# Sixteen moves by DMA instead of twelve moves and four copies by ScalarE, for the transposed exponentials of blocks 6 and 7

## The chip, the cores and the metric

One core of one Trainium2 chip. The metric is the device time of one execution in microseconds, the median of several runs.

## The reference, cut to what is computed

A layer of latent attention with a norm behind it, and a feed-forward layer with low-rank experts and a norm. 1024 tokens of width 512, 32 heads, causal mask.

```python
q_lat = jnp.einsum('bhsd,hdr->bhsr', q_nope, wuk)
scores = jnp.einsum('bhsr,btr->bhst', q_lat, c_kv) + jnp.einsum('bhsd,btd->bhst', q_rope, k_rope[:, 0])
scores = scores / jnp.sqrt(jnp.float32(DN + DR))
scores = jnp.where(causal, scores, jnp.finfo(scores.dtype).min)
probs = jax.nn.softmax(scores, axis=-1)
out_lat = jnp.einsum('bhst,btr->bhsr', probs, c_kv)
...
x = _layernorm(x + _L0_attn_ref(x, ...), axis=-1)
x = _layernorm(x + _L0_ffn_ref(x, ...), axis=-1)
```

The change concerns one step between `probs` and `out_lat`: the matmul with the values needs the exponentials with the keys on the partitions, so they have to be transposed.

## The kernel before, in words

The 32 heads are worked in 16 rounds g of one pair of heads. A round has 16 units u. A unit is one head of the pair (h = u % 2) and one block of 128 queries against all keys up to it: units 0 to 7 are blocks 0 to 3, units 8 to 15 are blocks 7, 6, 5, 4 (`block_of`). In each unit TensorE makes the scores (`score`, L583 to L587), VectorE masks them and finds the lower bound for the exponential (`mask_unit`, L1209), ScalarE takes the exponential (`exponentials`, L912). Scores stand in two double banks, so the scores of unit u wait for the exponential of unit u-2. Between the scores TensorE does other work, by a fixed list (`filler`): queries of the next pair (L564 to L568), attention of the pair before (`attend`, L606), its output projection (L629 to L631).

Transposing is done in two ways. Units 0 to 3 (in the last round 12 to 15 too) go through TensorE (`turn`, L598) and are put down by ScalarE or VectorE (`put_down`, L893, L1222). All others are "far": VectorE transposes within squares of 32 by 32 (`turn_far`, L1227), in place, and then whole groups of squares have to go from partitions 32a to their home at partitions 32b. There are 16 groups (a, b) for each of three batches: batch 0 is blocks 6 and 7 (tile far_sb, units 8 to 11, 128 KB a group), batch 1 blocks 4 and 5 (far_sb, units 12 to 15, 96 KB), batch 2 blocks 2 and 3 (far_first, units 4 to 7, 56 KB). The twelve groups with a != b are moved by DMAs that SyncE issues (`move_far`, L451). The four with a == b stay on their partitions and are copied by an engine into the tile turned: batch 0 by ScalarE (`keep_far`, L921: one copy behind unit 14's exponential, two behind unit 15's, one behind unit 0's of the next round), batch 1 by GpSimd (`keep_near`, L1108), batch 2 by ScalarE (`keep_first`, L928).

All order is written out by hand, an instruction list for each engine, with semaphores. SyncE's queue runs through this in each round g, from unit 13 on: batch 0 of round g, four moves, the read of the inverse row sums (L463), the other moves; then in round g+1 batch 1 of round g (the profile shows these 8 and 12 moves as one row x20); the write of the inverse (L455); the loads of the weights qw (L504) and ow (L507); a read of the inverse (L463); batch 2 (L451, far_first); the write of the inverse (L455). Batch 0 starts when VectorE has transposed unit 11, batch 1 when it has transposed unit 15, batch 2 when it has transposed unit 7. In the last round the loads for the feed-forward layer stand in this queue, the bias (L514, into swp) behind batch 1 of round 14; ScalarE waits for all of them ahead of L987.

Attention of the pair of round g-1 runs in round g in two halves. The first half (`start_attend0`) is in units 0 and 1, the second half (queries 512 to 1023, `start_attend1`) begins in unit 9 and waits for batch 0 and batch 1, moved and kept.

The queries of the next pair need a rotary step: ScalarE copies them to raw, swaps halves by four DMAs on its own queue (swp<-raw, L422, L423), GpSimd multiplies and adds (L1081, L1082, L1085), and ScalarE rounds the result (`round_query`, L867). For queries 512 to 1023 the DMAs are issued in units 13 and 14, and the rounding is in units 0 and 2 of the next round. `round_attended` is L935, `round_n` (the fused output weights, made by L615) is L931.

Of the kernel before, what the change touches and what calls it, by code (L numbers as in the profile page):

```python
# [9 lines left out]
ACT = mybir.ActivationFunctionType  # L10
# [22 lines left out]
UNITS = 2 * T  # L33
LAG = 2
NEAR, LAST_FAR = 4, 12
ST_W = 256
UNF = 16
BIG = 3.0e38
# [10 lines left out]
def far_count(pair, u):  # L49

    return (UNITS - NEAR) * pair + u - NEAR + 1
# [106 lines left out]
def build(nc, xT, xres, wq_down, wk, qw, ow, tables, ident, ident16, mask16, rank_tab, ffn_w, bias, out):  # L158
    with ExitStack() as ctx:
# [6 lines left out]
        def sem(name):  # L166
            return ctx.enter_context(nc.semaphore(name))
# [200 lines left out]
        exped = sem("exped")  # L368
        far_turned = sem("far_turned")
        far_moved = [sem(f"far_moved{n}") for n in range(3)]  # L370
        far_kept = sem("far_kept")
        near_kept = sem("near_kept")
        first_kept = sem("first_kept")
        inverted = sem("inverted")
# [51 lines left out]
        def _(sp):  # L426
# [15 lines left out]
                        sp.dma_start(keys[R - lo:2 * R - lo, 1 - c, cols].bitcast(F32),  # L442
                                     keys[lo:lo + R, c, cols].bitcast(F32)).then_inc(keys_placed[c], 16)

            def move_far(n, batch, lo=0, hi=12):

                sp.wait_ge(far_turned, far_count(n, (11, 15, 7)[batch]))
                if n >= 1:
                    sp.wait_ge(att_done, 2 * n - batch // 2)
                for a, b in [(a, b) for b in range(4) for a in range(4) if a != b][lo:hi]:  # L450
                    sp.dma_start(far_home(batch, a, b), far_group(batch, a, b)).then_inc(far_moved[batch], 16)  # L451

            def write_inverse(n, c):
# [33 lines left out]
            for g in range(PAIRS):  # L487
                if g == 0:
                    turn_first(1, 0)
                    turn_first(1, 1)  # L490
                    place_keys(1)
                if g == PAIRS - 1:
                    n = KD * D
                    sp.wait_ge(st_rot_lo, 2 * PAIRS)
                    sp.wait_ge(job_done, done_at(g - 1, "m"))
                    sp.dma_start(up_w, ffn_w[:, n + KD * HW:]).then_inc(ld_ffn, 16)
                    sp.dma_start(hr_w, ffn_w[:, n:n + KD * HW].rearrange("p (k n) -> p k n", k=KD)).then_inc(ld_ffn, 16)
                if g >= 1:
                    move_far(g - 1, 1)
                    write_inverse(g - 1, 1)  # L500
                if g + 2 < PAIRS:
                    sp.wait_ge(st_rot_lo, 2 * (g + 1) + 2)
                    sp.wait_ge(job_done, done_at(g, "m"))
                    sp.dma_start(qw_sb[:, :], qw[g + 2, :, :]).then_inc(ld_qw, 16)  # L504
                if g >= 1:
                    sp.wait_ge(job_done, done_at(g, "n"))
                    sp.dma_start(ow_sb[:, :], ow[g, :, :]).then_inc(ld_ow, 16)  # L507
                    read_inverse(g - 1, 1)
                if g == 1:
                    sp.dma_start(rank_sb[:, :, :], rank_tab.rearrange("p (i e) -> p i e", e=NE)).then_inc(ld_ffn, 16)  # L510
                if g == PAIRS - 1:
                    sp.wait_ge(rope_set, 12 * PAIRS)
                    sp.dma_start(base_w, ffn_w[:, 0:KD * D].rearrange("p (k n) -> p k n", k=KD)).then_inc(ld_ffn, 16)
                    sp.dma_start(bias_sb, bias.partition_broadcast(P).rearrange("p a s -> p (a s)")).then_inc(ld_ffn, 16)  # L514
                if g == 0:
                    sp.wait_ge(job_done, done_at(0, "v_1"))
                    sp.dma_start(y[:, :, :], xres.rearrange("(i p) d -> p i d", p=P)).then_inc(ld_y, 16)
                move_far(g, 2)
                write_inverse(g, 0)
                if g + 1 < PAIRS:  # L520
                    move_far(g, 0, 0, 4)
                    read_inverse(g, 0)
                    move_far(g, 0, 4, 12)
                else:
                    read_inverse(g, 0)
                    move_far(g, 0)
# [8 lines left out]
        def _(pe):  # L535
# [112 lines left out]

            def start_attend1(n, g):

                pe.wait_ge(far_moved[0], 12 * UNF * (n + 1))
                pe.wait_ge(far_kept, 4 * (n + 1))
                if n < PAIRS - 1:
                    pe.wait_ge(far_moved[1], 12 * UNF * (n + 1))
                    pe.wait_ge(near_kept, 4 * (n + 1))
                else:
                    pe.wait_ge(act_freed, free_at(g, "t15_0"))
                    pe.wait_ge(dve_freed, free_at(g, "t15_1"))
                pe.wait_ge(att_scaled, 2 * n + 1)

            def start_attend0(n):

                pe.wait_ge(act_freed, free_at(n, f"t{NEAR - 1}_0"))
                pe.wait_ge(far_moved[2], 12 * UNF * (n + 1))
                pe.wait_ge(first_kept, 4 * (n + 1))
                if n >= 1:
                    pe.wait_ge(att_scaled, 2 * n)
                else:
                    pe.wait_ge(raw_set, 2)
# [167 lines left out]
        def _(act):  # L837
# [56 lines left out]

            def exponentials(g, u):
                if u >= T and g >= 1:
                    act.wait_ge(far_moved[(u - T) // 4], 12 * UNF * g)
                    if u >= 12:
                        act.wait_ge(near_kept, 4 * g)
                elif u >= NEAR and g >= 1:  # L900
                    act.wait_ge(far_moved[2], 12 * UNF * g)
                elif g >= 1:
                    act.wait_ge(job_done, turned_at(g - 1, u))
                if g >= 1 and u % 8 == 0:
                    act.wait_ge(inverted, 2 * g - 1 + u // 8)
                act.wait_ge(masked, UNITS * g + u + 1)
                if far(g, u):
                    o = far_probs(u).rearrange("p b (j q) -> p j b q", q=32)
                    scores = score_ps(u).rearrange("p (j b q) -> p j b q", b=4, q=32)
                else:  # L910
                    o, scores = probs(u), score_ps(u)
                act.activation(o, scores, ACT.Exp, scale=-1.0, bias=low_col[:, u:u + 1],  # L912
                               accum_out=sum_col[:, u // 8, column(u):column(u) + 1]).then_inc(exped, 1)

            def keep_far(n, groups):

                act.wait_ge(far_turned, far_count(n, 11))
                if n >= 1:
                    act.wait_ge(att_done, 2 * n)
                for a in groups:  # L920
                    act.activation(far_home(0, a, a), far_group(0, a, a), ACT.Copy).then_inc(far_kept, 1)  # L921

            def keep_first(n, a):

# [12 lines left out]
            def extra(g, u):  # L937
# [34 lines left out]
                    turn_query(g + 1, 1, u - 13)  # L972
                if u == 13 and g + 2 < PAIRS:
                    rotary_weights(g + 2)
                if u == 14:
                    keep_far(g, (0,))
                if u == 15:
                    keep_far(g, (1, 2))
                if u == 0 and old:
                    keep_far(g - 1, (3,))  # L980
                if u == 15 and not nxt:
                    round_attended(g, 0)
                if g == PAIRS - 1 and u == 10:
# [26 lines left out]

            round_n(PAIRS - 1, PAIRS)
            put_down(PAIRS, 0)
            keep_far(PAIRS - 1, (3,))
            put_down(PAIRS, 1)

            def copy_x1(i):
# [498 lines left out]
```

## Time and profile before

| | us |
|---|---|
| median of 3 runs | 689.05 |
| lowest, highest | 685.43, 689.54 |
| profiled execution | 687.13 |
| its span, first to last instruction | 685.3 |
| TensorE busy (matmul) | 649.7 |
| VectorE busy | 545.8 |
| ScalarE busy | 468.4 |
| GpSimd busy | 435.7 |

Rounds 1 to 14 are the stretch from about 68 us to 579 us, round 15 ends at about 620 us, and the feed-forward layer follows. In timelines a row is a start in us from the span's start, a length in us, the engine (PE, DVE, ACT, POOL; with a q its sequencer, SPq for SyncE's queue), the line, the operation, out<-in, a count, and in brackets the engine's idle time before it with what ended it. The length of a DMA's row is that of its issue; its landing comes later. PEclk is the granted share of TensorE's full clock.

### The profile page before, as it was taken

To read this page: it belongs to the slowest core of one execution; us is meant where nothing else is said; L and a number is where in the kernel's file an instruction comes from. 1 tells how busy PE (TensorE), PEld (TensorE's weight loads), DVE (VectorE), ACT (ScalarE), POOL (GpSimd) and SP (SyncE) were. 2 spreads that over 40 slices of the span, in tenths; PEclk is the share of its full clock that TensorE was granted. 3 is DMA by queue.
4 is the path that set the end of the run, shared out by engine and by line. 5 is a ranking of instruction groups with operands and counts; after the bars stand their busy time and mean duration, and the time that the engine had idled before them with its cause. 6 is when DMAs were issued, how large, how long until landed. Compare 5 with 4: busy or idle time off the path is not lost.

```text
span 685.3 us, 11062 instructions
## 1 busy us (share of the span) xinstructions
PE 649.7 (95%) x3215; PEld 443.0 (65%) x3215; DVE 545.8 (80%) x1209; ACT 468.4 (68%) x1008; POOL 435.7 (64%) x390
## 2 busy tenths in 40 slices
PE   7967999999999999999999999999999999889895
PEld 3455666676767676666666666667666767555874
DVE  1578688888888888888888888888888888858765
ACT  2367768595858686867777786859585868565624
POOL 1024968777686959595959686877768695503551
PEclk9989999999999999999999999999999999999999
DMA  8436747566565747474837474756656564851003
GB/s 306 127 103 186 180 127 186 148 155 179 142 185 123 203 121 200 111 212 100 209 97 187 121 197 130 172 163 162 170 140 189 125 163 117 217 151 48 1 1 122
DMA packets 91515, 102.37 MB, mean 149 GB/s; under 512 B 13889, under 2 KB 74689, under 8 KB 91201
## 3 DMA queue, kind: packets, MB, share of 16 engines
q1 hardware_dynamic: 85696, 93.81, 51.5%
q10 hardware_dynamic: 5760, 7.87, 3.9%
q8 instruction: 26, 0.43, 0.3%
q14 instruction: 33, 0.26, 0.1%
HBM read 35.83 MB, written 2.23 MB: 56 GB/s over the span
## 4 chain that ended last, share of the span: by engine, by line
PE 64%; POOL 9%; ACT 7%; DVE 6%; DMA 5%; issue 5%; SPq 3%; ACTq 0%; POOLq 0%; DVEq 0%
PE bank_ps L606 15%; PE bank_ps L583 9%; PE bank_ps L585 7%; PE bank_ps L587 7%; DMA swp<-raw 3%; POOL swp L1081 3%; POOL raw L1085 3%; POOL raw L1082 3%; PE bank_ps L629 3%; PE bank_ps L630 2%; PE bank_ps L631 2%; PE bank_ps L723 2%; SPq L451 2%; PE bank_ps L564 2%; ACT far_sb L912 2%
## 5 line engine op out<-in xcount | busy, mean ns | idle before, releaser
L1209 DVE CUSTOM_DVE_ANT_0 bank_ps<-bank_ps,maskrow 128x128 f32<-128x128 f32 (+7 forms) x256 | 194.9, 762 | 81.2 <-PE bank_ps L587 79.8
L912 ACT ACTIVATE far_sb<-bank_ps,low_col 128x1024 f32<-128x1024 f32 (+3 forms) x128 | 121.8, 951 | 93.7 <-DVE low_col L1209 93.6
L606 PE MATMUL bank_ps<-turned,values 128*64 128x512 f32 (+3 forms) x768 | 141.9, 498 | 2.0 <-ACT turned L928 2.0
L583 PE MATMUL bank_ps<-key_hi,q_hi 128*128 128x512 f32 (+5 forms) x384 | 124.4, 378 | 12.7 <-ACT far_sb L912 4.6
L1227 DVE STREAM_TRANSPOSE far_sb<-far_sb 128x1024 f32<-128x1024 f32 (+3 forms) x124 | 127.9, 1040 | 0.5
L583 PEld LDWEIGHTS bank_ps<-key_hi,q_hi 128*128 128x128 f32 x384 | 66.9, 190 | 83.9 <-issue 54.4
L1081 POOL TENSOR_TENSOR swp<-swp,cos_sin 64x512 f32<-64x512 f32 x60 | 77.0, 1284 | 58.4 <-DMA swp<-raw 53.5
L585 PE MATMUL bank_ps<-key_lo,q_hi 128*128 128x512 f32 (+5 forms) x384 | 111.7, 345 | 0.0
L587 PE MATMUL bank_ps<-key_hi,q_lo 128*128 128x512 f32 (+5 forms) x384 | 111.1, 344 | 0.0
L1092 POOL TENSOR_TENSOR q_lo<-raw,q_hi 128x512 fp32r<-128x512 f32 x60 | 76.6, 1287 | 52.0 <-ACT q_hi L867 50.7
L606 PEld LDWEIGHTS bank_ps<-turned,values 128*64 128x64 f32 x768 | 48.4, 136 | 67.7 <-issue 61.0
L1254 DVE TENSOR_TENSOR y<-y,bank_ps 128x512 f32<-128x512 f32 x128 | 81.5, 666 | 2.3 <-PE bank_ps L631 2.3
L1085 POOL TENSOR_TENSOR raw<-raw,swp 64x512 f32<-64x512 f32 x60 | 76.4, 1273 | 4.7
L1098 POOL TENSOR_TENSOR att_lo<-att,att_hi 128x512 fp32r<-128x512 f32 x31 | 40.2, 1295 | 57.6 <-ACT att_hi L935 57.6
L1082 POOL TENSOR_TENSOR raw<-raw,cos_sin 64x512 f32<-64x512 f32 x60 | 76.7, 1278 | 0.0
L585 PEld LDWEIGHTS bank_ps<-key_lo,q_hi 128*128 128x128 f32 x384 | 71.6, 191 | 6.5 <-issue 0.2
L587 PEld LDWEIGHTS bank_ps<-key_hi,q_lo 128*128 128x128 f32 x384 | 71.6, 191 | 5.3
L921 ACT ACTIVATE turned<-far_sb 32x1024 f32<-32x1024 f32 x64 | 67.6, 1057 | 4.1 <-issue 2.8
L912 ACT ACTIVATE far_first<-bank_ps,low_col 128x384 f32<-128x384 f32 (+1 forms) x64 | 40.9, 639 | 34.8 <-DVE low_col L1209 34.7
L629 PE MATMUL bank_ps<-n_hi,att_hi 128*128 128x512 f32 x128 | 52.3, 409 | 2.1 <-ACT att_hi L935 2.1
L1108 POOL COPY turned<-far_sb 32x768 f32<-32x768 f32 x60 | 49.3, 822 | 3.6
L630 PE MATMUL bank_ps<-n_lo,att_hi 128*128 128x512 f32 x128 | 50.3, 393 | 0.0
(166 smaller groups left out, 1089.1 us busy)
## 6 DMA issues: line engine op xcount, KB each, us to landing
turned<-far_sb SPq DMA_DIRECT2D x192, 128.0 KB, 2.9
turned<-far_sb SPq DMA_DIRECT2D x180, 96.0 KB, 2.2
turned<-far_first SPq DMA_DIRECT2D x192, 56.0 KB, 2.2
qw_sb<-in_qw SPq DMA_DIRECT2D x16, 576.0 KB, 4.5
ow_sb<-in_ow SPq DMA_DIRECT2D x16, 576.0 KB, 6.0
att<-inv_rows SPq DMA_DIRECT2D x64, 128.0 KB, 3.3
swp<-raw ACTq DMA_DIRECT2D x120, 64.0 KB, 2.6
y<-in_x SPq DMA_DIRECT2D x1, 2048.0 KB, 12.2
```

Of the source, the lines that this page charges most:

```text
L583: pe.matmul(o, q_hi[:, h, qs], key_hi[:, h, keys], start=True, stop=False)
L585: pe.matmul(o, q_hi[:, h, qs], key_lo[:, h, keys], start=False, stop=False)
L587: mm = pe.matmul(o, q_lo[:, h, qs], key_hi[:, h, keys], start=False, stop=True)
L606: mm = pe.matmul(bank_ps[R * h:R * h + R, ATT_BANK, s:], values[:, j, :], turned_keys(c, h, j), start=(j == 0), stop=(j == 4 * c + 3))
L912: act.activation(o, scores, ACT.Exp, scale=-1.0, bias=low_col[:, u:u + 1], accum_out=sum_col[:, u // 8, column(u):column(u) + 1]).then_inc ...
L1081: pool.tensor_tensor(swp[rows, c, :], swp[rows, c, :], cos_sin[rows, 1, cols], ALU.mult).then_inc(rope_set, 1)
L1082: pool.tensor_tensor(raw[rows, c, h, :], raw[rows, c, h, :], cos_sin[rows, 0, cols], ALU.mult).then_inc(rope_set, 1)
L1085: pool.tensor_tensor(raw[rows, c, h, :], raw[rows, c, h, :], swp[rows, c, :], ALU.add).then_inc(rope_set, 1)
L1092: pool.tensor_tensor(q_lo[:, h, cols], raw[:, c, h, :], q_hi[:, h, cols].bitcast(F32), ALU.subtract).then_inc(q_lo_set, 1)
L1209: dve.tensor_tensor_reduce(out=o, in0=o, in1=maskrow[:, S - width(u):], scale=-SCALE, scalar=BIG, op0=ALU.add, op1=ALU.min, accum_out=low_ ...
L1227: dve.transpose(far_probs(u), far_probs(u)).then_inc(far_turned, 1)
L1254: dve.tensor_tensor(y[:, i, :], y[:, i, :], o, ALU.add).then_inc(dve_freed, 1)
```

## The change

ScalarE's four copies of batch 0 go, with their semaphore far_kept. SyncE moves all 16 groups of batch 0, those with a == b too; batches 1 and 2 are as before. `MOVES` holds the number of moves of each batch, and the waits for them count with it.

```diff
+MOVES = (16, 12, 12)
...
-            def move_far(n, batch, lo=0, hi=12):
+            def move_far(n, batch, lo=0, hi=16):
...
-                for a, b in [(a, b) for b in range(4) for a in range(4) if a != b][lo:hi]:
+                for a, b in [(a, b) for b in range(4) for a in range(4) if a != b or batch == 0][lo:hi]:
                     sp.dma_start(far_home(batch, a, b), far_group(batch, a, b)).then_inc(far_moved[batch], 16)
...
                     move_far(g, 0, 0, 4)
                     read_inverse(g, 0)
-                    move_far(g, 0, 4, 12)
+                    move_far(g, 0, 4)
...
             def start_attend1(n, g):
-                pe.wait_ge(far_moved[0], 12 * UNF * (n + 1))
-                pe.wait_ge(far_kept, 4 * (n + 1))
+                pe.wait_ge(far_moved[0], MOVES[0] * UNF * (n + 1))
...
-            def keep_far(n, groups):
-
-                act.wait_ge(far_turned, far_count(n, 11))
-                if n >= 1:
-                    act.wait_ge(att_done, 2 * n)
-                for a in groups:
-                    act.activation(far_home(0, a, a), far_group(0, a, a), ACT.Copy).then_inc(far_kept, 1)
...
-                if u == 14:
-                    keep_far(g, (0,))
-                if u == 15:
-                    keep_far(g, (1, 2))
-                if u == 0 and old:
-                    keep_far(g - 1, (3,))
```

On SyncE's queue, in a middle round, this stands before and now (far_sb 32x4x256 is batch 0, 32x4x192 batch 1, far_first batch 2; here the lines are one further down now). Before:

```order
L451 DMA turned<-far_sb 32x4x256 x4
L463 DMA att<-inv_rows 64x512 x2
L451 DMA turned<-far_sb 32x4x256 x8
L451 DMA turned<-far_sb 32x4x192 x12
L455 DMA inv_rows<-inv_row 8x128
L504 DMA qw_sb<-in_qw 128x1152
L507 DMA ow_sb<-in_ow 128x1152
L463 DMA att<-inv_rows 64x512 x2
L451 DMA turned<-far_first 32x2x224 x12
```

Now:

```order
L452 DMA turned<-far_sb 32x4x256 x4
L464 DMA att<-inv_rows 64x512 x2
L452 DMA turned<-far_sb 32x4x256 x12
L452 DMA turned<-far_sb 32x4x192 x12
L456 DMA inv_rows<-inv_row 8x128
L505 DMA qw_sb<-in_qw 128x1152
L508 DMA ow_sb<-in_ow 128x1152
L464 DMA att<-inv_rows 64x512 x2
L452 DMA turned<-far_first 32x2x224 x12
```

Four more moves stand between the read of the inverse and batch 1; nothing else changes its place.

On ScalarE's list, from unit 14 to unit 2 of the next round (L912 is an exponential, L921 a kept copy, L867 the rounding of a query, L893 a unit put down). Before:

```order
L912 ACTIVATE far_sb,sum_col<-bank_ps,low_col 128x5x4x32
L422 DMA swp<-raw 32x512
L423 DMA swp<-raw 32x512
L921 ACTIVATE turned<-far_sb 32x4x256
L912 ACTIVATE far_sb,sum_col<-bank_ps,low_col 128x5x4x32
L921 ACTIVATE turned<-far_sb 32x4x256 x2
L912 ACTIVATE probs_sb,sum_col<-bank_ps,low_col 128x128
L867 ACTIVATE q_hi<-raw 128x512
L921 ACTIVATE turned<-far_sb 32x4x256
L912 ACTIVATE probs_sb,sum_col<-bank_ps,low_col 128x128
L893 ACTIVATE turned<-bank_ps 128x4x32
```

Now:

```order
L912 ACTIVATE far_sb,sum_col<-bank_ps,low_col 128x5x4x32
L422 DMA swp<-raw 32x512
L423 DMA swp<-raw 32x512
L912 ACTIVATE far_sb,sum_col<-bank_ps,low_col 128x5x4x32
L912 ACTIVATE probs_sb,sum_col<-bank_ps,low_col 128x128
L867 ACTIVATE q_hi<-raw 128x512
L912 ACTIVATE probs_sb,sum_col<-bank_ps,low_col 128x128
L893 ACTIVATE turned<-bank_ps 128x4x32
```

The three places of L921 are gone, and the exponentials of units 15, 0 and 1 follow without them.

## Rows read from the trace of the kernel before

**Rows 1.** The page: busy us, share of the span and instructions of each engine.
```profile
PE 649.7 (95%) x3215; PEld 443.0 (65%) x3215; DVE 545.8 (80%) x1209; ACT 468.4 (68%) x1008; POOL 435.7 (64%) x390
```

**Rows 2.** Stretch, a middle round: busy PE, PEld, DVE, ACT, POOL; PEclk, DMA share, GB/s.
```profile
325.12:361.31 36.19, 36.01 (x184) 24.54 (x183) 30.76 (x68) 26.98 (x60) 27.01 (x25) 1.00 0.61 156
```

**Rows 3.** Timeline of SyncE's queue: start us, us, issues (six places).
```profile
69.14 14.50 SPq L451 DMA_DIRECT2D turned<-far_sb  x20
...
288.09 14.03 SPq L451 DMA_DIRECT2D turned<-far_sb  x20
...
324.16 13.20 SPq L451 DMA_DIRECT2D turned<-far_sb  x20
...
350.73 0.49 SPq L455 DMA_DIRECT2D inv_rows<-inv_row  x1
356.41 0.58 SPq L451 DMA_DIRECT2D turned<-far_sb  x1
...
542.10 12.98 SPq L451 DMA_DIRECT2D turned<-far_sb  x20
```

**Rows 4.** Timeline of PE: second half of attention begins (rounds 1, 7, 8, 14).
```profile
88.08 0.65 PE L606 MATMUL bank_ps<-turned,values 128*64 128x512 f32 x2
...
305.73 0.65 PE L606 MATMUL bank_ps<-turned,values 128*64 128x512 f32 x2
...
341.92 0.65 PE L606 MATMUL bank_ps<-turned,values 128*64 128x512 f32 x2
...
559.53 0.65 PE L606 MATMUL bank_ps<-turned,values 128*64 128x512 f32 x2
```

**Rows 5.** Line L921 alone: count, ns min/median/max, first and last start.
```profile
L921 ACT ACTIVATE turned<-far_sb x64: 1045/1057/1062, 68.2 to 623.1; 32x1024 f32<-32x1024 f32 x64
```

**Rows 6.** Timeline of POOL and ACT, round 8, units 1 and 2.
```profile
329.67 1.27 POOL L1085 TENSOR_TENSOR raw<-raw,swp 64x512 f32<-64x512 f32 x1
...
330.98 0.63 ACT L867 ACTIVATE q_hi<-raw 128x512 fp32r<-128x512 f32 x1 [0.47 <-POOL raw L1085]
```

**Rows 7.** Timeline of PE, round 1, unit 2.
```profile
72.71 0.39 PE L583 MATMUL bank_ps<-key_hi,q_hi 128*128 128x256 f32 x1 [1.04 <-ACT probs_sb L912]
```

**Rows 8.** Timeline of all engines in the tail, 604 to 640 us.
```profile
620.79 1.08 PE L615 MATMUL bank_ps<-ow_sb 128*64 128x512 f32 x4
...
622.06 0.58 ACT L931 ACTIVATE n_hi<-bank_ps 128x512 fp32r<-128x512 f32 x1
```

**Rows 9.** Line L451 alone (x372 moves of far_sb), and a stretch table of its moves.
```profile
L451 SPq DMA_DIRECT2D turned<-far_sb x372: 585/605/1760, 65.1 to 617.6; - x186
...
324.20:329.40 5.20, 5.20 (x37) 3.44 (x36) 4.62 (x13) 5.06 (x11) 5.04 (x5) 1.00 0.88 207
```

**Rows 10.** Line L451, last two moves of rounds 8 and 7: us to landing.
```profile
DMA to landing us min/median/max: 2.5/2.5/2.5
...
DMA to landing us min/median/max: 2.9/3.0/3.1
```

**Rows 11.** SyncE from 295.3; queue q8 in 296-298.5, in 194-196.5, whole span.
```profile
295.32 4.86 SPq L451 DMA_DIRECT2D turned<-far_sb  x6
...
q8 instruction: 1, 0.02, 3.4%
...
q8 instruction: 1, 0.02, 5.1%
...
q8 instruction: 26, 0.43, 0.3%
```

**Rows 12.** Timeline of all engines in the last round, 604 to 640 us.
```profile
604.32 1.06 ACT L987 ACTIVATE c_hi<-cos_sin 128x1024 fp32r<-128x1024 f32 x1 [2.69 <-DMA swp<-in_bias]
...
608.94 0.57 ACT L928 ACTIVATE turned<-far_first 32x448 f32<-32x448 f32 x1
...
609.77 2.61 PE L606 MATMUL bank_ps<-turned,values 128*64 128x512 f32 x8 [2.04 <-ACT turned L928]
```

**Rows 13.** Stretch table behind TensorE's wait in the last round (clock: PEclk).
```profile
610.60:613.80 3.20, 3.20 (x11) 1.79 (x8) 0.00 (x0) 0.45 (x2) 0.92 (x1) 0.50 0.57 134
```

More of the change, by code:

```diff
@@ L370, in build @@
         far_moved = [sem(f"far_moved{n}") for n in range(3)]
-        far_kept = sem("far_kept")
         near_kept = sem("near_kept")
@@ L649, in start_attend1 @@
             def start_attend1(n, g):
-                pe.wait_ge(far_moved[0], 12 * UNF * (n + 1))
-                pe.wait_ge(far_kept, 4 * (n + 1))
+                pe.wait_ge(far_moved[0], MOVES[0] * UNF * (n + 1))
                 if n < PAIRS - 1:
-                    pe.wait_ge(far_moved[1], 12 * UNF * (n + 1))
+                    pe.wait_ge(far_moved[1], MOVES[1] * UNF * (n + 1))
                     pe.wait_ge(near_kept, 4 * (n + 1))
@@ L663, in start_attend0 @@
                 pe.wait_ge(act_freed, free_at(n, f"t{NEAR - 1}_0"))
-                pe.wait_ge(far_moved[2], 12 * UNF * (n + 1))
+                pe.wait_ge(far_moved[2], MOVES[2] * UNF * (n + 1))
                 pe.wait_ge(first_kept, 4 * (n + 1))
@@ L896, in exponentials @@
                 if u >= T and g >= 1:
-                    act.wait_ge(far_moved[(u - T) // 4], 12 * UNF * g)
+                    act.wait_ge(far_moved[(u - T) // 4], MOVES[(u - T) // 4] * UNF * g)
                     if u >= 12:
@@ L900, in exponentials @@
                 elif u >= NEAR and g >= 1:
-                    act.wait_ge(far_moved[2], 12 * UNF * g)
+                    act.wait_ge(far_moved[2], MOVES[2] * UNF * g)
                 elif g >= 1:
@@ L1012, in _ @@
             put_down(PAIRS, 0)
-            keep_far(PAIRS - 1, (3,))
             put_down(PAIRS, 1)
```

## The prediction

> **What bounds the kernel now.** I read the page's busy shares first: TensorE has 95%, VectorE 80%, ScalarE 68% [rows 1]. A stretch table of one middle round, from the first matmul of L606 in round 8 to that in round 9, says more: TensorE is busy 36.01 of 36.19 us there, ScalarE 26.98 [rows 2]. So in the middle rounds the end is set by TensorE's own work, and whatever makes it wait is paid in full. SyncE's queue is not in the busy table, so I read its timeline: from 324.16 it issues 20 moves without a pause, 13.20 us, to 337.36 [rows 3]. TensorE's second half of attention (first L606 at 341.92) waits for the last of these moves [rows 4]. The reader is to see that this queue is a second long chain in every round, hidden behind TensorE by little.
>
> **What is taken away.** 64 copies of 1057 ns on ScalarE, 67.6 us in all [rows 5], 4.2 us in each of 16 rounds. How much of it lies on the path? In the middle rounds nothing. The copies stand in units 14, 15 and 0; after them, in unit 2, ScalarE still sits idle 0.47 us at L867 until GpSimd's rotary work (L1085, ends at 329.67 + 1.27 = 330.94) is done [rows 6], and GpSimd's work before that begins with the landing of swp<-raw and waits for no copy of ScalarE's. So the 4.2 us turn into idle time ahead of that same wait. Two places differ. In round 1 TensorE waits 1.04 us for an exponential that stands behind these copies [rows 7]; that is all there is to be had, and the move queue below takes it back, since it counts from a point before it. In the tail n_hi is rounded at 622.06, after att_hi and two of the copies; but it also needs the matmuls L615, which end at 620.79 + 1.08 = 621.87 [rows 8]. The gain is 622.06 - 621.87 = 0.2 us.
>
> **What is added on SyncE's queue.** Four moves of 128 KB a round, 64 in all. The trace shows no move between equal partitions; the nearest rows are the other moves of the same tile. 20 of them (8 of 128 KB, 12 of 96 KB) took 13.20 us [rows 3], 0.66 each, and the median of all 372 is 605 ns with some 40 ns between two [rows 9]. I take 0.65: 4 x 0.65 = 2.6 us. Bounds: four times the shortest issue, 0.585 [rows 9], gives 2.3; four with a slow one among them (1 us more, below) 3.6. I see nothing that would make them cheaper because they stay on their partitions: partitions don't appear in the time of an issue. The 16 DMA engines are 0.88 busy at 207 GB/s in that stretch [rows 9], so the transfers aren't far from a limit of their own either.
> The Trainium skill, page "Perfetto Trace Analysis", section "What 'DMA-bound' means", calls a queue whose track is solid with DMA slices bound by descriptor generation, not by the movement of data; the solid row of 20 moves looks like that. By the Trainium skill's page "DMA: Bandwidth & Descriptors" (Where 436 GB/s comes from) 128 KB at the fabric's 435 GB/s would take an estimated 0.3 us, 1.2 for four, and the whole sum would be some +1.5 us.
>
> **What is queued behind them.** The four stand ahead of all 12 moves of blocks 4 and 5 (the last 12 of the "x20"), then the inverse's write, the loads of qw and ow, the read of the inverse, and the moves of far_first with another write of the inverse. All these end at 350.73 + 0.49 = 351.22, and the next move, which waits for VectorE's transpose of unit 11, starts at 356.41 [rows 3]: 5.2 us are free there. So the delay is absorbed once a round and doesn't add up. What isn't covered is the wait of TensorE at the second half of attention.
>
> **The cover, round by round.** From the end of the "x20" row to TensorE's first L606 of the second half I get 88.08 - 83.64 = 4.44 us in round 1 and 559.53 - 555.08 = 4.45 in round 14 [rows 3, 4]. Of these 14 rounds nine lie between 4.4 and 5.0; five, the odd rounds 3 to 11, between 3.5 and 3.8, as 305.73 - 302.12 = 3.61 in round 7 [rows 3, 4]. A landing comes 2.5 us after its issue starts, 3.0 in round 7 [rows 10], so 1.9 (2.4) after the issue's end. Left as cover: 2.5 to 3.1 us in the nine, 1.6 to 1.9 in four of the five, 1.2 in round 7. The five have one slow issue among their moves (4.86 us for 6 where 6 x 0.65 = 3.9 is usual), at the moment of a 16 KB transfer of the instruction queue q8 [rows 11]. Its 26 transfers in 685 us are about three in two rounds, and TensorE has by far the most instructions [rows 1]; I take them to be TensorE's, tied to its place in the program, so the same five rounds will have them. Round 4 has such a transfer at 194 to 196.5, just behind its moves [rows 11]; with 2.6 us more it falls among them.
>
> **The sum.** Five rounds: 5 x 2.6 less covers of together 8.2 = 4.8. Nine rounds: together 0.3. Restart of TensorE after a wait: 0.26 us (L928 ends at 608.94 + 0.57 = 609.51, L606 starts at 609.77) [rows 12], in full for the five and the four closest of the nine, 0.2 for four others: 3.1. Round 4 with its slow issue: 1.0. Against that, the last moves now come behind the swp<-raw copies that share their time, and could land some 0.2 us sooner in nine rounds: -1.8. Together 7.4 us in rounds 1 to 14.
> The last round has a second path. ScalarE stands idle 2.69 us at L987 until the bias has landed, and soon after TensorE waits 2.04 us behind ScalarE [rows 12]. The bias is issued by SyncE behind the moves of blocks 6 and 7 and of blocks 4 and 5 of round 14, so it slides by the whole 2.6 us, and the end with it. The stall at attention in that round lies beside it and counts nothing.
> Sum: 7.4 + 2.6 - 0.2 = +9.8 us. The profiled execution took 687.13 us (span 685.3 and 1.8 around it), so 696.9. It lies 1.9 us under the median of the runs, 689.05, and inside their range; I stay with 696.9 and let the range take up the difference.
>
> **Rivals.**
> Bytes set the price. The engines' 207 GB/s at 0.88 busy [rows 9] make 235 GB/s when they are full: 4 x 131 KB / 235 = 2.2 us. The five rounds then cost 11.0 - 8.2 + 5 x 0.26 = 4.1, the nine nothing, less 5 x 0.2 for landings 3.1; the last round 2.2: +5.1 with the tail, 692.2. Against it: 96 KB and 128 KB are issued at one pace. The Trainium skill's ceiling (page "DMA: Bandwidth & Descriptors") belongs to this rival.
> Faster: ScalarE's exponentials are what TensorE waits for. Place: the starts of rounds, where short exponentials stand behind the copies, as in round 1 [rows 7]. If I have the releasers wrong, each of 14 rounds gains up to the 0.18 us that TensorE idles in it [rows 2], 2.5 together, round 1 the 1.04, the last round and tail up to half of the 2.04 [rows 12]: -4.6, 682.5. It decides only if the four moves cost less than the smallest cover, 1.2 us. For it speaks that TensorE and ScalarE do wait for each other's turn there; against it the 0.47 us that ScalarE idles after the copies.
> The clock. After the wait of 2.04 us TensorE's granted clock stood at 0.50 (1.2 instead of 2.4 GHz) for the stretch 610.6 to 613.8 [rows 13]. My stalls are 0.9 to 1.7 us in six rounds. If each were followed by such 3.2 us at half clock, 1.6 us more each: +9.6, 706.5. Against it: they are shorter, and full work stands on both sides of them.
>
> **How the numbers follow.** Chances: forecast 0.74, bytes 0.12, faster 0.04, clock 0.10. The forecast's own range is 692 (2.3 us for four moves, landings 0.4 sooner, no new slow issue) to 702 (3.6 us in every third round). 8 in 10 reach from 690 to 703, with the runs' own spread of 2 us to either side. About 1% is what a measurement of this kernel can tell from no change; 1% above the median is 695.9. The forecast case lies above it in three of four, the clock wholly: slower 0.66. Within 1%: bytes, the low end of the forecast, most of the faster rival: 0.31. Faster: 0.03.
>
> **What would show it.** Right: TensorE idle at the first L606 of the second half, ended by a DMA turned<-far_sb, 0.8 us or more in the odd rounds 3 to 11 and in round 4, about 0.2 in most others; SyncE's row of 24 instead of 20 moves at 15.6 to 16.7 us; the bias 2.6 us later in the last round; ScalarE idle more, at L867 above all. Wrong: a "x24" row under 14.5 us, no idle time before L606, or ScalarE's copies missed on the chain in the middle rounds. If the queue reaches its wait for unit 11's transpose late, the cost piles up and the time passes 703.

## The result, and the profile after

The changed kernel took 694.9 us (median of 4 runs, 691.92 to 699.96), the kernel before beside it 687.24 (684.62 to 689.54): ratio 1.0125, 95% interval 1.0084 to 1.0166. A second set gave 696.91 (690.49 to 698.63) against 688.04, ratio 1.0108 (1.0072 to 1.0143). So it is slower by 1.1 to 1.25%, some 7 to 9 us; forecast were 9.8, with a time of 696.9 and a range of 690 to 703. The profiled execution is the fastest of the first four: 691.92, span 690.1, so only 4.8 over the profiled one of before. The readings below come from it. A second profile, of a slower execution (697.20) of the same kernel, stands beside it where the two differ.

The page of the changed kernel, busy time and two of its groups (it answers to [rows 1]):

```profile
PE 651.3 (94%) x3215; PEld 444.3 (64%) x3215; DVE 546.6 (79%) x1209; ACT 404.5 (59%) x944; POOL 436.1 (63%) x390
...
L912 ACT ACTIVATE far_sb<-bank_ps,low_col 128x1024 f32<-128x1024 f32 (+3 forms) x128 | 122.3, 955 | 114.1 <-DVE low_col L1194 114.1
...
L867 ACT ACTIVATE q_hi<-raw 128x512 fp32r<-128x512 f32 x64 | 40.4, 631 | 22.4 <-POOL raw L1070 19.4
```

ScalarE is busy 63.9 us less than before, and idles instead, ahead of its exponentials (before: 93.7 us) and of the rounding of queries (before: 9.2 us for the same wait on GpSimd). TensorE, VectorE and GpSimd are as busy as before (649.7, 545.8 and 435.7 us there).

SyncE's queue in round 8, the tight round 11, and the free stretch behind (answers to [rows 3]):

```profile
319.82 2.54 SPq L452 DMA_DIRECT2D turned<-far_sb  x4
322.46 1.19 SPq L464 DMA_DIRECT2D att<-inv_rows  x2
323.75 15.97 SPq L452 DMA_DIRECT2D turned<-far_sb  x24
...
350.81 0.48 SPq L456 DMA_DIRECT2D inv_rows<-inv_row  x1
355.96 2.53 SPq L452 DMA_DIRECT2D turned<-far_sb  x4
...
432.78 17.17 SPq L452 DMA_DIRECT2D turned<-far_sb  x24
```

24 moves stand where 20 stood: 15.97 us instead of 13.20, so 2.77 for four, 0.69 each. Behind them the queue is idle from 351.29 to 355.96, 4.7 of the 5.2 us are still free, so the delay dies out within the round. Forecast were 15.6 to 16.7 us; round 11's row is 1.2 us longer than round 8's for the same count.

TensorE at the second half of attention (answers to [rows 4]), in rounds 8, 11 and 15:

```profile
341.47 0.65 PE L607 MATMUL bank_ps<-turned,values 128*64 128x512 f32 x2
...
451.63 0.65 PE L607 MATMUL bank_ps<-turned,values 128*64 128x512 f32 x2 [1.27 <-issue]
...
598.43 0.65 PE L607 MATMUL bank_ps<-turned,values 128*64 128x512 f32 x2 [1.15 <-issue]
```

The last moves of rounds 8 and 11, their time to landing:

```profile
L452 SPq DMA_DIRECT2D turned<-far_sb x1: 608/608/608, 339.1 to 339.1; - x1
...
DMA to landing us min/median/max: 2.2/2.2/2.2
...
L452 SPq DMA_DIRECT2D turned<-far_sb x2: 609/610/612, 448.7 to 449.3; - x2
```

The one of round 8 lands at 339.1 + 2.2 = 341.3, 0.17 us before TensorE begins there: the cover of 2.8 us is all but eaten, and nothing is paid. The one of round 11 (also 2.2) lands at 449.33 + 2.2 = 451.5 and TensorE starts 0.09 behind it: the wait that the profile puts down to "issue" is for this landing. Such waits of TensorE, read off all rounds: 0.56 in round 1, 0.57 in 5, 0.32 in 9, 1.27 in 11, 0.28 in 13, together 3.0, and 1.15 in round 15. The others have none. In the second profile of the same kernel they are 0.56, 0.56, 1.78, 1.17, 0.90, 0.82, 1.41, 0.54, 0.88 (rounds 1, 5 to 11, 13), together 8.6, and 1.92 in round 15.

In round 11 the queue q8 had a transfer among the moves. Stretch 435.5 to 438 of the changed kernel, DMA queues:

```profile
q1 hardware_dynamic: 408, 0.37, 64.1%
q8 instruction: 1, 0.02, 4.1%
```

The last round, ScalarE, then TensorE (answers to [rows 12]):

```profile
607.93 1.06 ACT L973 ACTIVATE c_hi<-cos_sin 128x1024 fp32r<-128x1024 f32 x1 [3.16 <-DMA swp<-in_bias]
608.90 0.99 ACT L912 ACTIVATE far_sb<-bank_ps,low_col 128x896 f32<-128x896 f32 x1
```

```profile
610.03 0.61 PE L584 MATMUL bank_ps<-key_hi,q_hi 128*128 128x384 f32 x2 [1.41 <-ACT far_sb L912]
...
613.39 3.20 PE L607 MATMUL bank_ps<-turned,values 128*64 128x512 f32 x8 [2.03 <-ACT turned L920]
```

ScalarE's wait for the bias grew by 0.47 us and TensorE's at 613.39 not at all (2.04 before). The wait of TensorE that does follow the late loads is the one at 610.03, 1.41 us, for the exponential that ScalarE takes right behind them (2.39 in the second profile). In the kernel before it was:

```profile
606.41 0.61 PE L583 MATMUL bank_ps<-key_hi,q_hi 128*128 128x384 f32 x2 [0.92 <-ACT far_sb L912]
```

Where the 4.8 us between the two profiled executions lie, from the start of the attention of each round: ahead of round 1 -0.5, rounds 1 to 14 +1.7, round 15 +2.4 (30.86 to 33.22), the tail +1.2. In the second profile rounds 1 to 14 are 7.6 us longer than before, round 15 3.4.

### The profile page after: what moved, and what is told of

The parts are those of the page before. It is cut to its first block, busy times and chain, and to the rows that moved or that the text cites. A ratio compares the mean times of both kernels' runs of the same rounds, so it can differ in the third digit from the quotient of the medians.

```text
span 690.1 us, 11017 instructions
## 1 busy us (share of the span) xinstructions
PE 651.3 (94%) x3215; PEld 444.3 (64%) x3215; DVE 546.6 (79%) x1209; ACT 404.5 (59%) x944; POOL 436.1 (63%) x390
## 4 chain that ended last, share of the span: by engine, by line
PE 73%; DVE 6%; POOL 6%; issue 4%; ACT 4%; DMA 4%; SPq 3%; ACTq 0%; POOLq 0%; DVEq 0%
PE bank_ps L607 16%; PE bank_ps L584 10%; PE bank_ps L586 8%; PE bank_ps L588 8%; PE bank_ps L630 4%; PE bank_ps L631 3%; PE bank_ps L632 3%; SPq L452 3%; PE bank_ps L723 2%; PE bank_ps L565 2%; POOL raw L1070 2%; POOL swp L1066 2%; DMA swp<-raw 2%; POOL raw L1067 2%; PE bank_ps L599 2%
## 5 line engine op out<-in xcount | busy, mean ns | idle before, releaser
L912 ACT ACTIVATE far_sb<-bank_ps,low_col 128x1024 f32<-128x1024 f32 (+3 forms) x128 | 122.3, 955 | 114.1 <-DVE low_col L1194 114.1
L1070 POOL TENSOR_TENSOR raw<-raw,swp 64x512 f32<-64x512 f32 x60 | 76.4, 1274 | 4.7
L912 ACT ACTIVATE far_first<-bank_ps,low_col 128x384 f32<-128x384 f32 (+1 forms) x64 | 41.0, 640 | 34.8 <-DVE low_col L1194 34.8
L867 ACT ACTIVATE q_hi<-raw 128x512 fp32r<-128x512 f32 x64 | 40.4, 631 | 22.4 <-POOL raw L1070 19.4
```

The costliest lines, as they stand in the source:

```text
L1070: pool.tensor_tensor(raw[rows, c, h, :], raw[rows, c, h, :], swp[rows, c, :], ALU.add).then_inc(rope_set, 1)
```

## The experiments

All times are medians; the kernel before ran beside each set (688.04, 686.78 and 688.01 in the three sets), and ratios are to it.

**The changed kernel once more**, with a profile of its own.

> The changed kernel itself, for a narrower interval. Queue theory (SyncE issues four more moves of 0.65 us a round; TensorE waits for the last of them, and the bias comes late): +5 to +10 us against before. Transfer theory (the bytes on the DMA engines cost, not the issues): the same here; the other runs tell the two apart.

Measured: 696.91, ratio 1.0108. The stalls of its profile are listed above. Round 6, which has no stall in the other profile, waits 1.78 us here. SyncE's last two moves of round 6, the DMA queues from 265.5 to 268, and TensorE:

```profile
L452 SPq DMA_DIRECT2D turned<-far_sb x2: 601/607/613, 264.7 to 265.4; - x2
...
DMA to landing us min/median/max: 2.2/3.2/4.1
```

```profile
q8 instruction: 1, 0.02, 3.4%
...
turned<-far_sb SPq DMA_DIRECT2D x1, 96.0 KB, 4.1
```

```profile
269.53 1.94 PE L607 MATMUL bank_ps<-turned,values 128*64 128x512 f32 x8 [1.78 <-issue]
```

The issues are on time, but the last move lands 4.1 us after its start instead of 2.2, with a q8 transfer at 266.7, just behind it. In the first profile rounds 6, 8 and 10 have no such transfer near their moves, here they have one at 266.7, 341.2 and 414.9. Each profile has 26 of these transfers, always in the same rounds: in rounds 1 to 14 each odd round gets one near its start and one some 25 us later, behind its moves, and each even round gets one, 16.3 to 20.8 us after the start of its attention in the first profile and 14.5 to 20.8 in the second. The last landing of a round without delay comes some 16.6 us after that start, so the transfer of an even round is clear of the moves in some executions and not in others. What shifts it isn't shown. With it shift the rounds that stall: 3.0 + 1.15 us of stalls went with an execution of 691.92, 8.6 + 1.92 with one of 697.20. That would account for the spread of this kernel's runs over some 8 us; only these executions of it have a profile.

**Half of the change.** Two of the four kept groups by DMA, two by ScalarE.

```diff
-for a, b in [... if a != b][lo:hi]:
+for a, b in [... if a != b or (batch == 0 and a < 2)][lo:hi]:
...
-pe.wait_ge(far_kept, 4 * (n + 1))
+pe.wait_ge(far_kept, 2 * (n + 1))
...
```

> Two of the four groups that stay on their partitions go by DMA, two stay with ScalarE. Queue theory: 1.3 us a round, which the cover hides in rounds 1 to 14 (no idle time of TensorE at the second half of attention over 0.2 us); the bias 1.3 us later in the last round: +1 to +2 us against before. A theory by which each move costs in proportion: half of the changed kernel's loss, +3 to +4 us.

Measured: 689.36, ratio 1.001 (0.9985 to 1.0034). SyncE's row in round 8:

```profile
322.37 14.58 SPq L451 DMA_DIRECT2D turned<-far_sb  x22
```

Two moves add 1.38 us (14.58 against 13.20); the cover, 1.6 us and more in rounds 1 to 14 but for one (1.1), holds that in the main. Not wholly: TensorE waits 0.68 us in round 12, 0.56 in 14 and 1.22 in 15, where no wait over 0.2 was expected in rounds 1 to 14; in rounds 12 and 14 a q8 transfer stands just behind the last move, which lands 3.5 us after its issue's end. Half of the moves cost 0.1%, less than 0.4% by the interval, and all of them 1.1 to 1.25%. So the cost isn't in proportion to the moves: it begins where the cover ends.

**The same four moves from another queue.** ScalarE issues them about where it copied (two behind unit 15's exponential, two behind unit 0's), so the same bytes go, and SyncE's queue is as before.

```diff
-act.activation(far_home(0, a, a), far_group(0, a, a), ACT.Copy).then_inc(far_kept, 1)
+act.dma_start(far_home(0, a, a), far_group(0, a, a)).then_inc(far_kept, 16)
...
```

> All sixteen groups go by DMA, but the four that stay on their partitions are issued on ScalarE's own queue, where the copies stood. The DMA engines carry the same bytes as in the changed kernel. Queue theory: SyncE's row is 20 moves in 13.2 us again, TensorE doesn't wait at the second half of attention, the bias comes as before: within 2 us of before. Transfer theory: the moves on SyncE's queue land later all the same, as slow as the changed kernel, +5 to +10 us.

Measured: 687.09, ratio 0.9985 (0.9963 to 1.0008). Round 8, SyncE and TensorE:

```profile
319.49 2.54 SPq L453 DMA_DIRECT2D turned<-far_sb  x4
...
323.44 13.37 SPq L453 DMA_DIRECT2D turned<-far_sb  x20
```

```profile
341.18 0.65 PE L608 MATMUL bank_ps<-turned,values 128*64 128x512 f32 x2
```

TensorE has no wait at the second half of attention in rounds 1 to 14 (0.79 us in round 15). The whole loss is gone with all bytes still moved. So it is the place in SyncE's queue that costs. The bytes do show: from the first issue of batch 0 to the last landing it takes 339.69 - 319.49 = 20.20 us in round 8, against 339.09 - 320.22 = 18.87 before and 341.30 - 319.82 = 21.48 in the changed kernel.

**Each added move in two halves**: eight issues for the same bytes.

```diff
+if a == b:
+    for x in (0, 2):
+        sp.dma_start(far_home(batch, a, b)[:, x:x + 2, :], far_group(batch, a, b)[:, x:x + 2, :]
+                     ).then_inc(far_moved[batch], 16)
...
```

> The changed kernel with each of the four added moves cut in two of half the columns: eight issues a round in place of four, the same bytes. Queue theory: 4 x 0.6 = 2.4 us more a round, with no cover left, in rounds 1 to 14 and in the last round: 15 x 2.4 = +36 us against the changed kernel, about 731 us. Transfer theory: no different from the changed kernel, 695 us.

Measured: 750.54 (748.77 to 755.82), ratio 1.0914 (1.0872 to 1.0956), 20 us more than expected. SyncE, TensorE and a stretch table (us, busy PE, PEld, DVE, ACT, POOL, PEclk, DMA share, GB/s) of one middle round:

```profile
349.21 1.93 SPq L457 DMA_DIRECT2D turned<-far_sb  x3
...
353.21 1.27 SPq L454 DMA_DIRECT2D turned<-far_sb  x2
354.52 2.54 SPq L457 DMA_DIRECT2D turned<-far_sb  x4
```

```profile
372.82 0.65 PE L612 MATMUL bank_ps<-turned,values 128*64 128x512 f32 x2 [3.59 <-issue]
```

```profile
353.00:372.80 19.80, 16.24 (x86) 11.36 (x85) 16.79 (x41) 12.27 (x33) 18.69 (x18) 1.00 0.69 165
372.90:376.60 3.70, 3.70 (x10) 1.24 (x11) 0.00 (x0) 0.00 (x0) 1.81 (x2) 0.56 0.92 319
```

Two halves (L454) take 1.27 us, two whole moves (4 in 2.54) the same 1.27: an issue of 64 KB costs what one of 128 KB costs. The stalls are longer than the 2.4 us that the four added issues make. They are 2.5 us in rounds 4 and 6, the only ones of rounds 1 to 14 without a q8 transfer near the moves, and 3.3 to 4.0 in the twelve others. The round comes to some 40.9 us instead of 36.1: 3.5 are the stall, and the other 1.3 go with the clock. Right behind the wait of 3.59 us the granted clock is 0.56 in that stretch, that is at the lower of its two levels (1.2 GHz) for most of it. This happens in 13 of rounds 1 to 14, in all but round 4.

**The read of the inverse ahead of batch 0.** The two DMAs of the read stand before the first move instead of behind the fourth, so the moves run through.

```diff
-move_far(g, 0, 0, 4)
-read_inverse(g, 0)
-move_far(g, 0, 4)
...
+read_inverse(g, 0)
+move_far(g, 0)
```

> The changed kernel with one difference in SyncE's queue: the read of the inverse (two issues, 1.3 us with its pause) stands ahead of the moves of blocks 6 and 7, in the 5 us in which the queue waits anyway, not among them. Queue theory: 1.3 us of cover come back in every round: the waits of TensorE in rounds 1 to 14 of the changed kernel (0.3 to 1.3 us) go, the bias comes 1.3 us earlier: 3 to 5 us faster than the changed kernel, still 1 to 2 us slower than before by the last round. If the stalls came from elsewhere: no different from the changed kernel.

Measured: 688.26, ratio 1.0023 (1.0002 to 1.0044).

```profile
318.36 18.49 SPq L452 DMA_DIRECT2D turned<-far_sb  x28
```

All 28 moves are out at 318.36 + 18.49 = 336.85, 18.5 us after the first, where the changed kernel needs 19.9. A step of 1.4 us, without any change to what moves, takes back nearly all of the 7 to 9 us, more than the 3 to 5 that were expected: that is how steep the edge of the cover is. What stalls are left in its profile are 0.35 us in round 14 and 0.41 in 15.

**The bias alone.** The roundings at L987 (L973) wait for one semaphore that the bias too counts on, though they read only the base weights. With a semaphore of its own for the bias they can start earlier. Tried on the kernel before, on the changed one, and on the changed one with the read ahead.

```diff
-sp.dma_start(bias_sb, ...).then_inc(ld_ffn, 16)
+sp.dma_start(bias_sb, ...).then_inc(ld_bias, 16)
...
-act.wait_ge(ld_ffn, 5 * UNF)
+act.wait_ge(ld_ffn, 4 * UNF)
...
```

> The kernel before, with the bias of the feed-forward layer counted by a semaphore of its own, so that ScalarE's L987 waits for the other four loads only and GpSimd waits for the bias much later. In the trace of before the base weights landed at 601.4 and the bias at 604.3. If the last round is set by the bias: 2.5 to 3 us faster than before. If something else ends the wait there: within 0.5 us.

> The changed kernel with the same edit. ScalarE then waits for the base weights, which come 2.6 us late too. Queue theory: 2 to 3 us faster than the changed kernel, and as much slower than before_bias as the changed kernel is than before, 5 to 9 us, less some 1 us that the cover in the last round takes. If the late bias is the whole loss: equal to before_bias.

> Changed kernel with both edits (read of the inverse ahead, bias counted apart). Queue theory: no stall in the middle rounds, the base weights in time: within 1 us of before_bias and 2 to 3 us faster than before. If ScalarE's relief were worth anything, it would show here: faster than before_bias by more than 1 us.

Measured: before with it 685.70, ratio 0.9981 (0.9959 to 1.0004), where 2.5 to 3 us were expected; changed with it 696.09, 1.0145 (1.0105 to 1.0185); with the read ahead too 687.48, 1.0009 (0.9985 to 1.0033). ScalarE in the changed kernel with it:

```profile
615.47 1.06 ACT L974 ACTIVATE c_hi<-cos_sin 128x1024 fp32r<-128x1024 f32 x1 [3.15 <-DMA cos_sin<-in_ffn]
```

The base weights land only 0.8 us before the bias here, so the same wait has another name, and 1.2 us before it (601.03 and 602.21) in the kernel before, not the 2.9 that the expectation counted on. So the bias could not be parted from the loads as a whole; the roundings three units later, below, do that. The third kernel tells something else: with the queue and the bias both relieved, the 64 copies less on ScalarE bring nothing (687.48 against 685.70).

**Issues without bytes.** The kernel before, with five DMAs of 4 KB to a spare tensor on SyncE's queue, behind the moves of batch 0 and ahead of batch 1; nothing reads them.

```diff
+sp.wait_ge(spared, 5 * UNF * g)
+for x in range(5):
+    sp.dma_start(spare[x, :, :], id32[0:8, :]).then_inc(spared, 16)
```

> The kernel before, its copies on ScalarE kept, with five issues of 4 KB (8 partitions to a spare row in HBM, nobody waits for them but the next round) on SyncE's queue behind the moves of blocks 6 and 7: 5 x 0.53 = 2.6 us of issues, almost no bytes. If issues alone cost what the changed kernel pays: the last move lands as late as there (21.4 us after the first of its stretch), stalls of 0.5 to 1.8 us in about half of the rounds, +6 to +9 us against before. If the bytes of the added moves are a part of it, as the late landings in the run with ScalarE's queue suggest (20.2 us with the bytes and without the issues, 18.9 before): about 20.9 us, smaller stalls, +2 to +5 us.

Measured: 693.23 (691.42 to 693.83), ratio 1.0078 (1.0052 to 1.0103).

```profile
185.23 2.03 SPq L531 DMA_DIRECT2D spare<-id  x5
187.36 7.89 SPq L453 DMA_DIRECT2D turned<-far_sb  x12
```

They took 2.03 us, 0.41 each instead of the 0.53 that was expected, so it is a delay of 2.1 us, not 2.6. It costs 5.2 us, most of the loss, with almost no bytes. In round 4 the last landing is at 196.82, 20.9 us after the first issue (175.96). That is the number of the second branch, but the delay was the smaller one too, so it doesn't tell the two branches apart.

**Copies without anything in their place.** The kernel before with 60 of the 64 copies left out (the kept groups of all later rounds are those of the first, so the output differs), which bounds what ScalarE's relief can be worth.

```diff
-pe.wait_ge(far_kept, 4 * (n + 1))
+pe.wait_ge(far_kept, 4)
...
 def keep_far(n, groups):
+    if n >= 1:
+        return
```

> The kernel before without ScalarE's copies from round 1 on (60 of 64 left out, so attention reads the kept groups of round 0 there), nothing put on SyncE's queue: ScalarE's relief alone. Queue theory: worth 0 to 1.5 us (the waits at a round's start in the first and last rounds). If ScalarE's relief matters and the moves eat it up: 3 to 6 us faster than before.

Measured: 686.16, ratio 0.9975 (0.9951 to 1.0). The relief is worth between nothing and 3.4 us by the interval, 1.9 by the medians.

**The roundings three units later.** L987 (L973) moved from units 10 and 11 of the last round to unit 13, behind all that the second attention needs, so that the late loads hold up nothing. In both kernels.

```diff
-if g == PAIRS - 1 and u == 10:
+if g == PAIRS - 1 and u == 13:
     act.wait_ge(ld_ffn, 5 * UNF)
-if g == PAIRS - 1 and u in (10, 11):
-    x = u - 10
-    act.activation(base_hi[x], base_w[:, 2 * x:2 * x + 2, :], ACT.Copy).then_inc(w_hi_set, 1)
+    for x in range(2):
+        act.activation(base_hi[x], base_w[:, 2 * x:2 * x + 2, :], ACT.Copy).then_inc(w_hi_set, 1)
```

> The kernel before with ScalarE's wait for the feed-forward loads and both roundings of the base weights behind unit 13 of the last round, in an idle stretch of 3.7 us, not in units 10 and 11. If the loads' wait is on the path: the 0.92 us that TensorE waits behind ScalarE there goes, and 0.2 us more: 1 to 1.5 us faster than before. The wait of 2.04 us behind it stays, since it was there with the bias counted apart.

> The changed kernel with the same edit. Its loads come 2.6 us later than before, and this takes them off the path. If the late loads are worth 2.6 us in the changed kernel as I predicted: 2 to 3 us faster than the changed kernel (697 in this set of runs), and its distance to before_late is only what TensorE waits at the second half of attention, rounds 1 to 15, 5 to 8 us. If the loads' wait only lies beside TensorE's stall in that round: within 1.5 us of the changed kernel.

Measured: before with it 684.02 (681.96 to 685.86), ratio 0.9942 (0.9922 to 0.9963), the one version here that is faster than the kernel before clear of its interval; changed with it 692.11, ratio 1.007 (1.0045 to 1.0095). TensorE in the last round, kernel before with it, then the changed one with it:

```profile
608.24 1.73 PE L606 MATMUL bank_ps<-turned,values 128*64 128x512 f32 x8 [1.98 <-ACT turned L928]
```

```profile
615.98 1.55 PE L607 MATMUL bank_ps<-turned,values 128*64 128x512 f32 x6 [1.98 <-ACT turned L920]
```

The wait of 2 us is there with no late load ahead of it. The loads are worth 4.0 us in the kernel before, where 1 to 1.5 were expected, and 4.8 in the changed one (696.91 - 692.11, from two sets), where 2 to 3 were. Between the profiled executions of the kernel before, without and with the edit, only 1.6 us lie (687.13 and 685.53), 1.3 of them in round 15, where the wait of 0.92 us is gone; where the rest of the 4.0 lies is not shown. With the loads out of the way the two kernels are still 8.1 us apart.

## Why the prediction was right, and where not

**The queue.** Right: the loss is made in SyncE's queue. The same bytes from ScalarE's queue cost nothing, more issues for the same bytes cost much more, issues with hardly any bytes cost 5.2 us, and 1.4 us taken out ahead of the moves give nearly all back. The delay was forecast at 2.6 us and measured 2.8 (2.77 in round 8); it is taken up once a round as forecast. The Trainium skill, page "Perfetto Trace Analysis", section "What 'DMA-bound' means", names the issuing engine's solid track and the 16 DMA engines as two separate bounds. The issues on SyncE follow the first: the row of 20 moves without a pause became one of 24, 2.77 us longer, and the last landing came 2.6 us later (round 8).

**The bytes.** I set them up as a rival, as if only one of the two could delay the landing. From the first issue to the last landing, in rounds without a q8 transfer: some 18.9 us before, 20.9 with issues and hardly any bytes, 20.2 to 21 with the bytes but not the issues, 21.5 with both. Issues alone add 2.0 us, bytes alone 1.3 to 2, both together 2.6, so the two don't add up. In the changed kernel the 2.6 are the row's 2.77 less 0.16 for the landing, which comes 1.57 us after the issue's end (1.73 before, round 8); the bytes add nothing to that that could be told. With the moves on ScalarE's queue the last one of round 8 lands at 339.7, 1.5 us before TensorE needs it (341.18); in the changed kernel 0.17 us before.

**The rounds that stall.** This step failed. The prediction let the five odd rounds 3 to 11 and round 4 pay, since a slow issue is tied to "TensorE's place in the program, so the same five rounds will have them". The place did hold to within some microseconds: the odd rounds have a transfer near their moves in both profiles of the changed kernel, rounds 1, 13 and 15 among them. What failed is the cost put on it and what was left out. Rounds 3, 4 and 7 had no stall in the first profile, and round 1 had one; in the second, rounds 6 and 10 had the two largest of rounds 1 to 14, and rounds 3 and 4 none again. What the runs show instead: with four more moves the landing in rounds without a stall is 0.1 to 0.2 us ahead of TensorE's start in even and odd rounds alike, 0.7 to 0.8 in rounds 2 and 12, and each stall found in rounds 1 to 14 goes with a q8 transfer near the moves of that round. A transfer among the moves delays their issues by 0.5 to 1.6 us (first to last issue 20.4 to 21.5 us instead of 19.9), one just behind the last move its landing, by 1.1 (round 8) and 1.9 us (round 6, both of the second profile); a few in the same stretch delay next to nothing (round 3 at 143.8, round 7 at 289.1).

**The size in rounds 1 to 14.** Forecast were 7.4 us: 4.8 for five rounds, 0.3 for nine, 3.1 for the restarts, 1.0 for round 4, -1.8 for landings. The stalls sum to 3.0, 8.6, 9.3 and 6.6 us in four profiles of the changed kernel (two as it is, one with the bias parted, one with the late roundings), 6.9 in the mean; the 14 rounds themselves are longer than before by 1.7, 7.6, 8.6 and 5.5. So the sum was of the right size by terms that were not, and that is luck in part: the nine rounds have no wait of 0.2 us each, a restart takes 0.09 us, not 0.26, and the transfers in even rounds, which made the two largest stalls of the second profile, were no term but for round 4. The landings come 1.57 us after the issue's end against 1.73 before (round 8), which is the 0.2 of the forecast. Its "1.9" for before took the last issue for a usual one of 0.6 us, and it lasted 0.79.

**The last round.** The term "slides by the whole 2.6 us, and the end with it" came out near in size and not by its mechanism: round 15 is 2.4 us longer in the first profile and 3.4 in the second. The bias is indeed issued 3.1 us later than before, counted from batch 0. But TensorE's wait of 2 us, which I put behind the bias, doesn't depend on it: it stands at 1.98 with the loads out of the way. What depends on the loads is the wait of 0.92 us for the exponential ahead of it, and that grew by 0.5 (to 1.41) and by 1.5 us (to 2.39). By the medians what slid cost 4.8 - 4.0 = 0.8 us, with the two intervals some 3 us to either side. And the stall at attention, which "counts nothing" in the prediction, is paid there: the second half of attention of round 15 begins 598.43 - 580.17 = 18.26 us after the first (16.35 before), 1.9 of the round's 2.4 us. So the stall of 1.15 to 1.92 us stands in the place of most of the missing 2 us. The tail's +1.2 us can't be laid to the change. It goes with a second stretch at half clock (640.8 to 644.2 here): the six profiles that have two such stretches in the tail, ahead of its end, have tails of 76.4 to 77.0 us, and the kernel with the moves on ScalarE's queue, which loses nothing, is one of them (77.0); the eight with one have 75.0 to 75.9, but for one of 76.4.

**ScalarE.** Right: the relief is worth nothing that can be told (ratio 1.0009 and 0.9975 in the two kernels that test it), though the interval of the second allows up to 3.4 us. Where 1.04 us of waiting for an exponential stood in round 1, 0.31 are left, and the attention of the same round then waits 0.56 for the moves: given and taken back, as forecast. In the tail n_hi is now rounded at 625.61, 0.05 us behind the matmuls that end at 624.48 + 1.08 = 625.56; it was 0.19 before, so 0.14 of the forecast's 0.2.

**The clock.** That rival was wrong at the sizes of this change: after waits of up to 1.78 us in rounds 1 to 14 the granted clock stayed at 1.00. After 3.3 to 4.0 us, in the kernel with the moves in halves, it fell each time. That is the larger part of the 20 us by which my own expectation missed there, and longer stalls are the rest: in its profiled execution (755.82) they sum to 53.6 us, 43 to 49 more than in the two of the changed kernel, where 36 were expected, and 14 to 16 us of what lies between these executions are not stalls.

## What to carry to other kernels

Before adding to a DMA queue, compare the last landing that somebody waits for with the moment at which it is needed, in each round: an addition inside that cover is free, and one that just passes it pays from then on for every late landing and slow issue that the cover had hidden. An unloaded engine is no gain while it waits for others, but its own queue may take the transfers at no cost that could be told, as ScalarE's did here. When a wait is put down to one cause, move that cause away in both kernels, since another may end within a microsecond of it, as the base weights did beside the bias.

## What the runs showed of the hardware

Transfers of the instruction queue q8, 16 KB each, keep their round but not their place in it. All 14 profiles have 26, one in each even round from 2 to 14 and two in each odd one up to 13. Round 6 had its one at 266.7 us in one execution of the changed kernel, just behind the last move, and at 273.3, clear of the moves, in another. One of them goes with up to 1.9 us more for a DMA of another queue (landing 4.1 instead of 2.2 us after the start). The Trainium skill, page "Runtime: NRT & Kernel Launch", section "Instruction fetch mechanics", calls the cost of a fetched block mostly hidden. No row here names the engine that fetches, so whether it ever waits isn't shown; for the transfers of SyncE's queue the 1.9 us are a cost that isn't hidden.

An issue on SyncE's queue costs 0.60 to 0.66 us for a move inside the on-chip memory, alike for 64, 96 and 128 KB, and 0.41 for 4 KB to memory outside. The same moves on ScalarE's queue took a like time each (0.64 and 0.77 us in round 8), at no cost to the kernel that could be told (ratio 0.9985).

TensorE's granted clock fell to its lower level after waits of 3.3 to 4.0 us between stretches of full work, and after one of 2.49 us (round 6 of the kernel with halves) but not after one of 2.52 (its round 4); it was low for some 3.4 us each time; after waits of up to 1.78 us in rounds 1 to 14 of the changed kernel it didn't. What else decides it stays open: it also fell in the last round of the changed kernel, after waits of 1.04 us at 587.34 and 0.83 us at 589.19, and in the tail behind a wait of 2.08 us at 639.46. Stretch table of the changed kernel there (columns as above):

```profile
589.40:592.80 3.40, 3.40 (x9) 2.27 (x9) 3.33 (x11) 1.46 (x5) 3.16 (x5) 0.53 0.82 257
...
640.80:644.00 3.20, 3.20 (x10) 2.53 (x9) 3.03 (x8) 0.44 (x2) 1.60 (x2) 0.50 0.03 5
```

The kernel before has a like wait in its tail (2.06 us at 635.90) and the full clock behind it, and with the roundings later it has the wait (2.07 at 632.77) and half clock from 633.7 to 637.1.
